# Keys of the layer-1 context attention: two parts on 128 partitions each, and four banks instead of two

**Profile.** How to read it: one execution, slowest core, us unless ns; L and a number is a source line. 1 busy time by engine, 2 the same in 40 slices (tenths; PEclk the granted TensorE clock), 3 DMA queues, 4 the chain that set the end, 5 groups by cost and what they waited for, 6 DMA issues and landing times. The chain is left out here.

```text
span 1939.0 us, 32237 instructions
## 1 busy us (share of the span) xinstructions
PE 1739.5 (90%) x12976; PEld 1210.1 (62%) x12976; DVE 981.9 (51%) x1504; ACT 1029.8 (53%) x1397; POOL 725.1 (37%) x370
## 2 busy tenths in 40 slices
PE   6889999999999999999999676788999999967795
PEld 2566777777667777777776544447544844444584
DVE  3576666675766766666661244336200600165585
ACT  1255555555555555555541232215899799823384
POOL 2006566575555756667574203002000200110244
PEclk9899999999999999999998878799999999987698
DMA  5460000000301200000030200004663456310495
GB/s 189 118 225 6 7 12 7 17 7 7 88 17 33 121 7 17 1 17 7 1 84 4 65 1 1 20 22 131 140 101 67 115 85 102 79 62 1 157 304 164
DMA packets 95123, 126.37 MB, mean 65 GB/s; under 512 B 22968, under 2 KB 74016, under 8 KB 90880
## 3 DMA queue, kind: packets, MB, share of 16 engines
q1 hardware_dynamic: 91712, 120.66, 23.1%
q0 software_dynamic: 768, 2.10, 0.3%
q10 hardware_dynamic: 2496, 1.54, 0.3%
HBM read 76.79 MB, written 26.48 MB: 53 GB/s over the span
## 5 line engine op out<-in xcount | busy, mean ns | idle before, releaser
L793 POOL TENSOR_TENSOR sums<-sums,probs 128x1024 f32<-128x1024 f32 x224 | 533.2, 2380 | 308.6 <-ACT probs L830 292.0
L894 DVE TENSOR_REDUCE part_max<-psum_banks 128x2 f32<-128x1024 f32 (+1 forms) x256 | 312.6, 1224 | 129.5 <-PE psum_banks L1075 127.5
L830 ACT ACTIVATE probs<-psum_banks 128x1024 f32<-128x1024 f32 x240 | 233.5, 1021 | 112.2 <-PE psum_banks L1125 111.6
L2774 ACT ACTIVATE probs<-psum_banks,k_inv_norm 128x1024 f32<-128x1024 f32 x256 | 257.8, 1212 | 1.6 <-PE psum_banks L2789 1.6
L885 DVE TENSOR_TENSOR keys<-psum_banks,keys 64x512 fp32r<-64x512 f32 x256 | 176.3, 689 | 154.8 <-ACT keys L806 150.5
L1139 PE MATMUL psum_banks<-probs,values 128*64 128x256 f32 x2048 | 249.8, 386 | 0.0
L806 ACT ACTIVATE keys<-psum_banks 64x512 fp32r<-64x512 f32 x256 | 151.6, 592 | 172.0 <-PE psum_banks L1043 168.5
L1139 PEld LDWEIGHTS psum_banks<-probs,values 128*64 128x64 f32 x2048 | 136.1, 137 | 86.4 <-issue 29.9
L813 ACT ACTIVATE values<-psum_banks 128x512 f32<-128x512 f32 x128 | 76.7, 599 | 171.7 <-PE psum_banks L1062 171.7
L2801 PE MATMUL psum_banks<-probs,values 128*32 128x256 f32 x2048 | 165.6, 396 | 2.3 <-ACT probs L2774 2.3
L1107 PEld LDWEIGHTS psum_banks<-q_hi,keys 128*128 128x128 f32 x1024 | 140.4, 191 | 12.7 <-issue 1.5
(11 more groups left out here) (478 smaller groups left out, 2738.2 us busy)
## 6 DMA issues: line engine op xcount, KB each, us to landing
k_pairs<-keys SPq DMA_DIRECT2D x192, 128.0 KB, 4.3
c_parts<-ctx_parts SPq DMA_DIRECT2D x48, 256.0 KB, 4.1
w_gate_up<-in_L_ffn_gate_proj_w SPq DMA_DIRECT2D x15, 512.0 KB, 4.8
w_gate_up<-in_L_ffn_up_proj_w SPq DMA_DIRECT2D x15, 512.0 KB, 6.0
w_down<-in_L_ffn_down_proj_w SPq DMA_DIRECT2D x15, 512.0 KB, 7.3
wk_pair<-wkv_parts SPq DMA_DIRECT2D x16, 256.0 KB, 3.0
wv_quad<-wkv_parts SPq DMA_DIRECT2D x8, 512.0 KB, 3.8
ctx_parts<-cA_hi SPq DMA_DIRECT2D x2, 2048.0 KB, 11.7
```

The lines of the kernel that those rows point to most:

```text
L793: pool.tensor_tensor(sums[:, :, :, :], probs[:, 0, :, :, :] if step == 1 else sums[:, :, :, :], probs[:, step % SLOTS, :, :, :], ALU.add). ...
L830: act.activation(probs[:, step % SLOTS, :, :, :], scores, ACT.Exp, scale=SCALE0).then_inc(p_ready, 1)
L894: dve.tensor_reduce(part_max[:, :, i, c], psum[:, bank:bank + 2, 0:width], AX, ALU.max).then_inc(m_read, 1)
L2774: act.activation(probs[:, step % PROB_SLOTS, :, :], psum[:, bank:bank + 2, :].rearrange("p t (a q) -> p (t a) q", q=L), ACT.Exp, scale=inv ...
```

**Timings so far.**

- median of 3 runs: 1945.61 us
- lowest and highest run: 1940.47 and 1947.49 us
- span of the profiled execution: 1939.0 us (no time of its own is given for it)
- PE busy: 1739.5 us, 90% of the span
- ACT busy: 1029.8 us, 53%
- DVE busy: 981.9 us, 51%
- POOL busy: 725.1 us, 37%
- mean granted PE clock: 0.942 of full

**Task.**

```python
Qp = query @ Wq + bq
K = _l2norm(key @ Wk + bk)          # over all 256 columns of a row
V = value @ Wv + bv
Q = _l2norm(Qp)
...                                 # split into 16 heads
scores = jnp.einsum('bhqd,bhkd->bhqk', Q, K) * SCALE
attn = jax.nn.softmax(scores, axis=-1)
out = jnp.einsum('bhqk,bhkd->bhqd', attn, V)
```

**Change tried.** The buffer `keys` is laid out by half `d` and part (0 high, 1 low) instead of by group, and both parts of a half stay on the partitions on which they were projected. So the high part of a half is one ACT instruction on 128 partitions instead of two on 64, and the low part one DVE instruction instead of two. The projected keys use four banks (0 to 3) in turn instead of two (2 and 3), so PE waits for the chunk before the last one. The copies to `k_pairs` read the high and the low part from the same partitions. The core of the diff:

```diff
+        def key_bank(c, d):
+            return 2 * (c % 2) + d
...
                 for c in range(CHUNKS):
-                    pool.wait_ge(squared, c * 2 + 4)
+                    pool.wait_ge(squared, c * 2 + 2)
...
-                        sp.wait_ge(k_hi, CHUNKS * 2)
-                        sp.wait_ge(k_lo, CHUNKS * 2 + 4)
+                        sp.wait_ge(k_hi, CHUNKS)
+                        sp.wait_ge(k_lo, CHUNKS)
...
                     for d in range(2):
-                        pe.wait_ge(k_lo, c * 4 + 2 * d + 2)
-                        pe.wait_ge(squared, c * 2 + d + 1)
+                        if c >= 2:
+                            pe.wait_ge(k_lo, (c - 2) * 2 + d + 1)
+                            pe.wait_ge(squared, (c - 2) * 2 + d + 1)
                         for n, (part, operand) in enumerate(passes):
-                            last = pe.matmul(psum[:, 2 + d, :], s.wkv[:, part, d * P:(d + 1) * P], operand[:, slot, :],
+                            last = pe.matmul(psum[:, key_bank(c, d), :], s.wkv[:, part, d * P:(d + 1) * P], operand[:, slot, :],
...
                     act.wait_ge(k_done, c * 2 + d + 1)
-                    for half in range(2):
-                        rows = slice(GD * half, GD * (half + 1))
-                        act.activation(keys[rows, 2 * d + half, bass.ds(c * CHUNK, CHUNK)], psum[rows, 2 + d, :],
-                                       ACT.Identity, bias=s.bk[rows, d:d + 1]).then_inc(k_hi, 1)
+                    act.activation(keys[:, d, 0, c * CHUNK:(c + 1) * CHUNK], psum[:, key_bank(c, d), :], ACT.Identity,
+                                   bias=s.bk[:, d:d + 1]).then_inc(k_hi, 1)
...
-                    act.wait_ge(k_lo, c * 4 + 2 * d + 6)
-                    act.activation(sq[:, d, :], psum[:, 2 + d, :], ACT.Square, bias=s.bk[:, d:d + 1]).then_inc(squared, 1)
+                    act.wait_ge(k_lo, c * 2 + d + 1)
+                    act.activation(sq[:, d, :], psum[:, key_bank(c, d), :], ACT.Square, bias=s.bk[:, d:d + 1]).then_inc(squared, 1)
...
-                    for half in range(2):
-                        rows, other = slice(GD * half, GD * (half + 1)), slice(GD * (1 - half), GD * (2 - half))
-                        dve.wait_ge(k_hi, c * 4 + 2 * d + half + 1)
-                        cols = bass.ds(c * CHUNK, CHUNK)
-
-                        dve.scalar_tensor_tensor(keys[other, 2 * d + half, cols], psum[rows, 2 + d, :],
-                                                 s.bk[rows, d:d + 1], keys[rows, 2 * d + half, cols].bitcast(F32),
-                                                 ALU.add, ALU.subtract).then_inc(k_lo, 1)
+                    cols = slice(c * CHUNK, (c + 1) * CHUNK)
+                    dve.wait_ge(k_hi, c * 2 + d + 1)
+                    dve.scalar_tensor_tensor(keys[:, d, 1, cols], psum[:, key_bank(c, d), :], s.bk[:, d:d + 1],
+                                             keys[:, d, 0, cols].bitcast(F32), ALU.add, ALU.subtract).then_inc(k_lo, 1)
...
-        hi, lo = GD * (g % 2) + HD1 * r, GD * (1 - g % 2) + HD1 * r
-        for i, row in enumerate((hi, lo, hi)):
+        row = GD * (g % 2) + HD1 * r
+        for i, part in enumerate((0, 1, 0)):
             to = GD * (r % 2) + HD1 * i
             sp.dma_start(s.k_pairs[to:to + HD1, half, r // 2, :].bitcast(F32),
-                         keys[row:row + HD1, g, cols].bitcast(F32)).then_inc(k_ready[half], 16)
+                         keys[row:row + HD1, g // 2, part, cols].bitcast(F32)).then_inc(k_ready[half], 16)
...
-        keys = core.sbuf(big, "keys1", [P, GROUPS, N], F32R)
+        keys = core.sbuf(big, "keys1", [P, DC, 2, N], F32R)
```

More of the change, by code:

```diff
@@ L2656, in _ @@
             def _(act):
-                act.sem_inc(squared, 2)
                 def keys_hi(c, d):
                     act.wait_ge(k_done, c * 2 + d + 1)
-                    for half in range(2):
-                        rows = slice(GD * half, GD * (half + 1))
-                        act.activation(keys[rows, 2 * d + half, bass.ds(c * CHUNK, CHUNK)], psum[rows, 2 + d, :],
-                                       ACT.Identity, bias=s.bk[rows, d:d + 1]).then_inc(k_hi, 1)
+                    act.activation(keys[:, d, 0, c * CHUNK:(c + 1) * CHUNK], psum[:, key_bank(c, d), :], ACT.Identity,
+                                   bias=s.bk[:, d:d + 1]).then_inc(k_hi, 1)
                 def squares(c, d):
                     act.wait_ge(n_done, c + 1)
-                    act.wait_ge(k_lo, c * 4 + 2 * d + 6)
-                    act.activation(sq[:, d, :], psum[:, 2 + d, :], ACT.Square, bias=s.bk[:, d:d + 1]).then_inc(squared, 1)
+                    act.wait_ge(k_lo, c * 2 + d + 1)
+                    act.activation(sq[:, d, :], psum[:, key_bank(c, d), :], ACT.Square, bias=s.bk[:, d:d + 1]).then_inc(squared, 1)
                 for c in range(CHUNKS):
@@ L2679, in _ @@
             def _(dve):
-                dve.sem_inc(k_lo, 4)
                 dve.sem_inc(v_kept, 2)
```

**Estimate beforehand.** TensorE was taken to bound the layer 1 context projection, so only the wait behind each batch's last chunk would shrink: about 1.4 us per batch, about 2.7 us in all, giving 1943 us, range 1937 to 1948.

**Effect.** Change in run time: +0.42%.

The kernel became slower: 1953.30 us median (1946.84 to 1960.84, 14 runs) against 1945.65 us (14 runs), ratio 1.0042, 95% interval 1.0028 to 1.0056, some 8 us. The profiled execution after took 1955.65 us and has a span of 1953.9 us, beside the 1939.0 us of before.

The account below looks back on a forecast made before the run.

Parts of the forecast that it names:

- A middle chunk: Layer 1 context key/value projection, eight chunks per batch: TensorE busy 5.60 of 5.60 us, so extra key banks remove no waits.
- An instruction on 128 partitions: Key high parts (ACT) and low parts (DVE): should last as long as on 64, saving some 22 and 25 us, nearly all off-path.
- The gain behind the last chunk: End of layer 1's context projection: TensorE's 1.59 us idle for the sum of squares shrinks, gaining about 1.4 us per batch.
- the 2.7 us of the sum: Whole kernel: total forecast gain from the shorter idle behind the last chunk in both batches, about 2.7 us, 0.14%.
- outside case: Copies feeding the attention: same-partition reads make each of 16 groups 1 us late, 1959 us; slower by over 0.5% had 0.05.

**Why the prediction was wrong.**

The main cause: the change lets the three copies for a head (the high part of its keys, the low part, the high part again) read from the same 16 partitions of SBUF, one after the other, where the low part used to lie on the opposite half. Copies that follow one another in the queue from the same partitions, or from partitions 32 apart, are slow: SP needed 11.75 us to issue 12 of them instead of 8.07. The changed kernel with only the low part's source put on the other half took 1942.4 us instead of 1953.3; the kernel before with only the low part's source put on the high part's partitions took 1955.3 us instead of 1945.5. (Both leave the right low part out of the scores; number, size and order of the copies stay.)

Point by point:

- A middle chunk is bound by TensorE and gains nothing from two more banks and fewer instructions: right. It took 5.60 us before and after, while DVE fell from 4.57 to 3.08 us and ACT from 4.10 to 2.75.
- An instruction on 128 partitions lasts as long as one on 64: right, 0.69 against 0.68 us on ACT and 0.75 on both for DVE.
- The gain behind the last chunk, forecast at 1.4 us per batch: right in its mechanism, a little smaller. TensorE's wait for the sum of squares fell from 1.59 to 0.44 us in both batches, so 2.3 us in all. With the copies made fast by another order, the two projections were 3.0 us shorter than before (50.77 + 48.76 - 49.50 - 47.04), as against the 2.7 us of the sum. Of the rest, 0.3 us is a shorter wait for the last context chunk (0.49 to 0.2), which the sum did not hold: that the two totals lie so close is partly luck.
- That this gain reaches the end of the kernel was taken for granted, and it did not: with fast copies the two attentions gave back 1.8 of the 3.0 us (the last section shows where).
- The step that failed: the copies were taken to be as fast as before. That reading high and low part from the same 16 partitions could make them late was priced as an outside case, 1 us at each of 16 halves of the attention (four groups of heads, two halves of the context rows, two batches), 1959 us in all, and a kernel slower by over 0.5% got a chance of 0.05. That mechanism is what happened. Its size was smaller: 11.6 us over the projections and attentions instead of 16, so that the kernel came out 0.42% slower, above the stated range and still within the 0.5% that had 0.88. Its places were others as well. With the load of the last context chunk put ahead of the copies, the two attentions stayed 4.8 us longer than with fast copies, about 0.4 us at each of the 12 later halves; and the projections became 6.8 us shorter, because in the changed kernel that load stands behind the copies in the queue. This second place was not in the sum.

What the trace of before already held: in the first batch TensorE waited 0.49 us for that same load, which stood directly behind the copies, so time that the copies lost there could come out on the path. Their issuing lost 3.7 us (11.75 - 8.07), and the wait grew by 2.8, to 3.27 us; the slower clock behind the wait cost 1.5 more (4.14 us for ten matmuls instead of 2.60). In the 12 us from the start of those copies the DMA share was 1.01: the DMA engines were busy all that time.

Why the attention loses only a little can be estimated: a half runs about 16 us, the next half's buffer is refilled in that time, and 12 copies with a median of 4.4 us from issue to landing need about 16 us at 11.75 us of issuing; at 8.07 us they need some 12.5. The median of one copy's landing hardly moved (4.3 to 4.4 us; 4.8 in the fast run with neighbours 16 apart, 4.9 in the slow one with 32) and tells nothing here; the time that the issuing took does.

**What to carry to other kernels.**

When a layout moves data to other partitions, price the DMA that reads it, not only the engines that write it: compute instructions did not care (0.69 against 0.68 us on ACT), and copies that follow one another from the same partitions, or from partitions 32 apart, cost up to 43 us here (407.05 us for the two projections and attentions with neighbours 32 apart, 363.83 with the same copies reading 16 apart). Order such copies so that neighbours read 16 or 64 partitions apart: the same 12 copies in another order, with no byte less, brought the changed kernel from 1953.3 to 1943.4 us. A queue that carries two streams makes one late when the other slows (6.8 of the 11.6 us lost here went when the context load was put ahead of the copies), so look in the SP queue for what stands behind the transfers that a change touches.

**What the runs showed that was not expected.**

Even with fast copies the kernel is not measurably faster than before: ratio 0.9995 (0.9979 to 1.0010) with the copies reordered. The projections gain 3.0 us, and the attentions give back 1.8 us (133.47 twice, against 132.91 and 132.27) with no wait for a copy.

The traces show where. In every one of these attentions the first matmul with the values starts 2.4 us after the first score matmul, at either level of TensorE's clock: the first 12 score matmuls took 1.59 and 1.65 us before and 0.98 with the copies reordered, and TensorE then waits for ACT's first probabilities. The first attention, before and then with the copies reordered:

```profile
1375.62 1.59 PE L2789 MATMUL psum_banks<-q_parts_turned,k_pairs 64*128 64x256 f32 x12 [1.37 <-PEq L2591]
1378.05 1.08 PE L2801 MATMUL psum_banks<-probs,values 128*32 128x256 f32 x8 [0.84 <-ACT probs L2774]
```

```profile
1374.92 0.98 PE L2786 MATMUL psum_banks<-q_parts_turned,k_pairs 64*128 64x256 f32 x12 [1.37 <-PEq L2595]
1377.35 1.08 PE L2798 MATMUL psum_banks<-probs,values 128*32 128x256 f32 x8 [1.45 <-ACT probs L2771]
```

So the lower level of the clock (1.2 GHz) costs nothing in these 2.4 us, and what counts is the clock behind them. Busy time by stretches from the start of the second attention, before:

```profile
1557.30:1561.30 4.00, 3.22 (x24) 2.04 (x24) 0.00 (x0) 3.99 (x4) 0.00 (x0) 0.50 0.69 121
1561.30:1565.30 4.00, 4.00 (x41) 1.66 (x38) 0.00 (x0) 3.38 (x4) 0.00 (x0) 0.73 1.07 176
1565.30:1569.30 4.00, 4.00 (x50) 1.81 (x48) 0.00 (x0) 4.00 (x5) 0.00 (x0) 1.00 0.66 102
```

and with the copies reordered:

```profile
1555.40:1559.40 4.00, 2.53 (x24) 1.50 (x24) 0.00 (x0) 3.99 (x4) 0.00 (x0) 0.74 0.73 127
1559.40:1563.40 4.00, 4.00 (x32) 1.60 (x32) 0.00 (x0) 2.76 (x4) 0.00 (x0) 0.50 1.05 166
1563.40:1567.40 4.00, 4.00 (x48) 1.69 (x40) 0.00 (x0) 3.63 (x4) 0.00 (x0) 0.90 0.60 107
```

The granted clock, the column behind POOL's, is 0.74, 0.50 and 0.90 instead of 0.50, 0.73 and 1.00; in the first attention it is 0.69, 0.50 and 0.95 instead of 0.52, 0.63 and 1.00. Before, TensorE had idled 1.59 and 1.37 us ahead of the attention, and its clock stood at the lower level from the attention's start on. With 0.44 and 1.37 us of idling the clock fell only within the first stretch and came back later, where TensorE sets the pace. An estimate of the cost: in the second and third stretch together the clock is lower by 0.33 of 4 us (0.18 in the first attention), which is 2.6 us more at half clock (1.4); one round of 4 score matmuls and 8 with the values takes 1.73 us at the lower level and 1.0 at the higher, so some 1.1 us (0.6) are lost. The attentions were 1.2 us (0.6) longer. So by this estimate the clock accounts for the 1.8 us; that the shorter idling is what made it fall later was not tried by a run of its own.
